# Three graph attention layers: the preparation of index rows and of the first feature table, reordered

## The edit

- The padded copies in DRAM are gone. The end rows of the first and last block are filled in SBUF, by iota on GpSimd for `dst` and by memset on VectorE for `src`; the end windows that lie in the edge list wholly or in part are then loaded over them straight from the input, by GpSimd's queue.
- All other window loads, those of `src` too, are issued by SyncE.
- The features, 125 partitions, are moved as 112 partitions in fifths and 13 partitions apart: one load, and two stores.
- TensorE turns and scores all features ahead of the index work, save for the pair firsts, which stand after the second scoring.
- ScalarE instead of VectorE copies the scores into the table rows, and VectorE instead of ScalarE the features.
- The order of the rest of VectorE's index work is changed, and the transpose of `src` and of the local rows follow the last scoring.

```diff
-    PE_STEPS = ("columns", "x_turned0", "x_turned1", "pair_firsts", "x_turned2", "base_row", "x_scores0", "locals_turned", "flags_summed", "x_turned3",
-                "x_scores1", "x_turned4", "x_scores2", "x_turned5", "src_turned", "x_scores3", "x_turned6", "x_scores4", "node_scores", "bases_spread", "factors_turned")
-    DVE_STEPS = ("rows_cast", "consts_made", "x_vectors", "firsts", "bases_made", "local_rows", "flags_made", "base_row_kept",
-                 "x_scored0", "path_known", "src_cast", "x_scored1", "mask_rows", "x_scored2", "indices_made", "factor_rows", "x_scored3", "x_scored4", "tables_made")
+    PE_STEPS = ("columns", "x_turned0", "x_turned1", "x_turned2", "x_scores0", "x_turned3", "x_scores1", "pair_firsts", "x_turned4", "x_scores2",
+                "x_turned5", "x_scores3", "x_turned6", "x_scores4", "src_turned", "base_row", "locals_turned", "flags_summed",
+                "node_scores", "bases_spread", "factors_turned")
+    DVE_STEPS = ("rows_cast", "consts_made", "x_vectors", "firsts", "bases_made", "local_rows", "flags_made", "src_cast", "mask_rows", "factor_rows",
+                 "indices_made", "base_row_kept", "path_known", "tables_made")
...
     def load_fifth(eng, c):
-        eng.dma_start(XI[:, c * CB:(c + 1) * CB, :], x.rearrange("(p k) c -> p k c", k=BLKS)[:, c * CB:(c + 1) * CB, :]
+        eng.dma_start(XI[0:XT0, c * CB:(c + 1) * CB, :], x[0:XT0 * BLKS, :].rearrange("(p k) c -> p k c", k=BLKS)[:, c * CB:(c + 1) * CB, :]
                       ).then_inc(sem("x_in0" if c < 2 else "x_in1"), 16)
 
-    def load_windows(eng, edges, rows, before, length, first, last, name, pad=0):
-
+    def load_windows(eng, edges, rows, before, length, c, name):
+
+        i0, i1 = max(1, CB * c), min(BLKS - 1, CB * (c + 1))
+        at = STEP * P * i0 - FRONT - before
+        eng.dma_start(rows[(i0 - CB * c) * TB:(i1 - CB * c) * TB, c, :],
+                      bass.AP(edges.tensor, at, [[STEP * P, i1 - i0], [P, TB], [1, length]])).then_inc(sem(name), 16)
+
+    def load_end_windows(eng, edges, rows, before, length, name):
+
+        for i, c in ((0, 0), (BLKS - 1, NCH - 1)):
+            r0 = i % CB * TB
+            starts = [STEP * P * i - FRONT - before + P * t for t in range(TB)]
+            whole = [t for t, at in enumerate(starts) if at >= 0 and at + length <= E]
+            t0, t1 = whole[0], whole[-1] + 1
+            eng.dma_start(rows[r0 + t0:r0 + t1, c, :],
+                          bass.AP(edges.tensor, starts[t0], [[P, t1 - t0], [1, length]])).then_inc(sem(name), 16)
+            t = t0 - 1 if i == 0 else t1
+            e0, e1 = max(0, -starts[t]), min(length, E - starts[t])
+            eng.dma_start(rows[r0 + t:r0 + t + 1, c, e0:e1],
+                          bass.AP(edges.tensor, starts[t] + e0, [[P, 1], [1, e1 - e0]])).then_inc(sem(name), 16)
+
+    def prepare_sp(sp):
+        sp.dma_start(XI[XT0:XP, :, :], x[XT0 * BLKS:N, :].rearrange("(p k) c -> p k c", k=BLKS)).then_inc(sem("x_in0"), 16)
+        load_fifth(sp, 1)
+        for c in range(NCH - 1):
+            load_windows(sp, dst, dR, EXT, RUN, c, "dst_rows")
+        load_fifth(sp, 3)
+        sp.wait_ge(sem("dst_ends_set"), 2)
+        load_windows(sp, dst, dR, EXT, RUN, NCH - 1, "dst_rows")
+        for c in range(NCH - 1):
+            load_windows(sp, src, sR, 0, P, c, "src_rows")
+        sp.wait_ge(sem("src_ends_set"), 2)
+        load_windows(sp, src, sR, 0, P, NCH - 1, "src_rows")
+        table0 = feats[0].rearrange("(p k) c -> p k c", k=BLKS)
         for c in range(NCH):
-            i0, i1 = max(first, CB * c), min(last, CB * (c + 1))
-            if i0 < i1:
-                at = STEP * P * i0 - FRONT - before + pad
-                eng.dma_start(rows[(i0 - CB * c) * TB:(i1 - CB * c) * TB, c, :],
-                              bass.AP(edges.tensor, at, [[STEP * P, i1 - i0], [P, TB], [1, length]])).then_inc(sem(name), 16)
-
-    def pad_ends(eng, edges, padded, front, trail, name):
-
-        eng.dma_start(padded[LEAD:LEAD + 20 * P].rearrange("(p e) -> p e", e=20), edges[0:20 * P].rearrange("(p e) -> p e", e=20)).then_inc(sem(name), 16)
-        eng.dma_start(padded[LEAD + 400 * P:LEAD + E].rearrange("(p e) -> p e", e=77), edges[400 * P:E].rearrange("(p e) -> p e", e=77)).then_inc(sem(name), 16)
-        eng.dma_start(padded[LEAD + E:PADALL].rearrange("(p e) -> p e", p=P), trail).then_inc(sem(name), 16)
-        eng.dma_start(padded[0:LEAD].rearrange("(p e) -> p e", p=P), front).then_inc(sem(name), 16)
-
-    def prepare_sp(sp):
-        load_fifth(sp, 1)
-        load_windows(sp, dst, dR, EXT, RUN, 1, BLKS - 1, "dst_rows")
-        load_fifth(sp, 3)
-        sp.wait_ge(sem("pads_made"), 3)
-        pad_ends(sp, dst, dst_p, lead, padD, "dst_padded")
-        pad_ends(sp, src, src_p, padS[:, 0:LEAD // P], padS, "src_padded")
-        sp.wait_ge(sem("dst_padded"), 64)
-        for i in (0, BLKS - 1):
-            load_windows(sp, dst_p, dR, EXT, RUN, i, i + 1, "dst_rows", LEAD)
-        sp.wait_ge(sem("src_padded"), 64)
-        for i in (0, BLKS - 1):
-            load_windows(sp, src_p, sR, 0, P, i, i + 1, "src_rows", LEAD)
+            sp.wait_ge(sem("X_copied"), c + 1)
+            sp.wait_ge(sem("x_scored"), c + 1)
+            own = slice(c * CB, (c + 1) * CB)
+            sp.dma_start(table0[0:XT0, own, :], X[0:XT0, own, :]).then_inc(sem("feats0_out"), 16)
+            if c >= NCH - 2:
+                rest = slice(0, (NCH - 1) * CB) if c == NCH - 2 else own
+                sp.dma_start(table0[XT0:XP, rest, :], X[XT0:XP, rest, :]).then_inc(sem("feats0_out"), 16)
         sp.wait_ge(sem("dve_made"), dve_count("local_rows"))
         sp.dma_start(dloc_d.rearrange("(c r) e -> r c e", r=CR), dlR).then_inc(sem("prep_rows_out"), 16)
-        for c in range(NCH):
-            sp.wait_ge(sem("X_copied"), c + 1)
-            sp.wait_ge(sem("dve_made"), dve_count(f"x_scored{c}"))
-            sp.dma_start(feats[0].rearrange("(p k) c -> p k c", k=BLKS)[:, c * CB:(c + 1) * CB, :],
-                         X[:, c * CB:(c + 1) * CB, :]).then_inc(sem("feats0_out"), 16)
         sp.wait_ge(sem("dve_made"), dve_count("mask_rows"))
...
+        pool.wait_ge(sem("iotas"), 9)
+        at = -FRONT - EXT
+        pool.iota(dR[0:TB, 0, :], pattern=[[1, RUN]], base=at - 1000, channel_multiplier=P).then_inc(sem("dst_ends_set"), 1)
+        at = STEP * P * (BLKS - 1) - FRONT - EXT - E - P * TB * (CB - 1)
+        pool.iota(dR[0:CR, NCH - 1, :], pattern=[[1, RUN]], base=at + 4000, channel_multiplier=P).then_inc(sem("dst_ends_set"), 1)
+        pool.wait_ge(sem("dst_ends_set"), 2)
+        load_end_windows(pool, dst, dR, EXT, RUN, "dst_end_rows")
+        pool.wait_ge(sem("src_ends_set"), 2)
+        load_end_windows(pool, src, sR, 0, P, "src_end_rows")
         pool.wait_ge(sem("dve_made"), dve_count("indices_made"))
-        pool.wait_ge(sem("feats0_out"), 16 * NCH)
+        pool.wait_ge(sem("feats0_out"), 16 * (NCH + 2))
         gather_block(pool, 0)
...
-        load_windows(act, src, sR, 0, P, 1, BLKS - 1, "src_rows")
         load_fifth(act, 2)
         load_fifth(act, 4)
-        for k in range(7):
+
+        def keep_columns(k):
             n = min(4, BLKS - 4 * k)
             act.wait_ge(sem("pe_prep"), pe_count(f"x_turned{k}"))
             nc.scalar.activation(xT[:, 0, :].rearrange("f (p k) -> f k p", k=BLKS)[:, 4 * k:4 * k + n, :],
                                  ps[5 + k % 2][:, 0:n * XP].rearrange("f (k p) -> f k p", p=XP), ACT.Copy).then_inc(sem("xT_made"), 1)
-            if 2 <= k:
-                c = k - 2
-                nc.scalar.activation(X[:, c * CB:(c + 1) * CB, 0:P], XI[:, c * CB:(c + 1) * CB, :], ACT.Copy).then_inc(sem("X_copied"), 1)
+
+        def keep_x_scores(c):
+            act.wait_ge(sem("pe_prep"), pe_count(f"x_scores{c}"))
+            nc.scalar.activation(X[:, c * CB:(c + 1) * CB, P:P + 4], ps[XBANK[c]][0:XP, 0:4 * CB].rearrange("p (k c) -> p k c", c=4),
+                                 ACT.Copy).then_inc(sem("x_scored"), 1)
+
+        keep_columns(0)
+        keep_columns(1)
+        keep_columns(2)
+        for c in range(NCH - 1):
+            keep_x_scores(c)
+            keep_columns(c + 3)
+        keep_x_scores(NCH - 1)
...
         turn_x(0)
         turn_x(1)
+        turn_x(2)
+        pe.wait_ge(sem("dve_made"), dve_count("x_vectors"))
+        score_x(0)
+        turn_x(3)
+        score_x(1)
         pe.wait_ge(sem("dve_made"), dve_count("firsts"))
         nc.tensor.matmul(ps[4][0:CR, 16:16 + NCH], lhsT=sF, rhs=dfirst, start=True, stop=True).then_inc(sem("pe_prep"), 1)
-        turn_x(2)
+        turn_x(4)
+        score_x(2)
+        turn_x(5)
+        score_x(3)
+        turn_x(6)
+        pe.wait_ge(sem("x_scored"), 2)
+        score_x(4)
+        pe.wait_ge(sem("dve_made"), dve_count("src_cast"))
+        for k in range(NCH):
+            last = nc.tensor.transpose(ps[1][:, k * CR:(k + 1) * CR], sRF[:, k, :], ident[0:CR, 0:CR])
+        last.then_inc(sem("pe_prep"), 1)
```

(85 more changed lines are left out.)

## What the kernel has to compute

```python
def gat(x, src, dst, W, a_src, a_dst, b, concat):
    h = (x @ W).reshape(n, heads, c)
    e = (h * a_src).sum(-1)[src] + (h * a_dst).sum(-1)[dst]
    e = where(e > 0, e, 0.2 * e)
    w = exp(e - segment_max(e, dst)[dst])
    alpha = w / (segment_sum(w, dst)[dst] + 1e-16)
    out = segment_sum(h[src] * alpha[:, :, None], dst)
    return (out.reshape(n, -1) if concat else out.mean(axis=1)) + b

h = x
for W, a_src, a_dst, b, sW, sb in layers:
    h = elu(gat(h, src, dst, W, a_src, a_dst, b, concat) + h @ sW + sb)
out = layernorm(x + h)
```

## Baseline

| | before |
|---|---|
| median of three runs | 1774.04 us (1773.34 to 1775.44) |
| profiled execution, and its span | 1773.72 us, 1772.0 us |
| TensorE matmul, busy | 1250.9 us (71%) |
| GpSimd, busy | 1216.5 us (69%) |
| VectorE, busy | 913.1 us (52%) |
| ScalarE, busy | 382.7 us (22%) |
| share of the chain that ended last | PE 37%, POOL 24%, DVE 14%, DMA 12%, issue 10% |
| mean granted TensorE clock | 0.799 of full speed |
| first gather starts | 52.30 us |

### Profiler output for the unedited kernel

One profiled execution on the slowest core, in us unless ns is written; L12 is line 12 of the kernel. 1 busy time (PEld: TensorE's weight loads), 2 busy tenths in 40 slices (PEclk: granted clock), 3 DMA queues, 4 the chain that ended last, 5 costly groups with the idle time before them and its releaser, 6 DMA issues.

```text
span 1772.0 us, 26649 instructions
## 1 busy us (share of the span) xinstructions
PE 1250.9 (71%) x8446; PEld 1204.0 (68%) x8446; DVE 913.1 (52%) x2592; ACT 382.7 (22%) x1124; POOL 1216.5 (69%) x1263
## 2 busy tenths in 40 slices
PE   5465776777677627787877777882777777787786
PEld 4355666666566526777777777771777777777786
DVE  4454555454555424554544455542566666666664
ACT  2011111111111201221211111220233333333333
POOL 0677777777777267777777777707777777777770
PEclk9987666665766658988889888885889888888889
DMA  3622333333333134454444444414444444444440
GB/s 91 176 64 75 76 77 76 79 79 75 77 77 77 37 101 116 131 131 131 131 128 129 128 129 130 125 39 116 128 133 132 135 131 132 130 133 132 133 119 10
DMA packets 115239, 188.22 MB, mean 106 GB/s; under 512 B 24832, under 2 KB 80050, under 8 KB 115092
## 3 DMA queue, kind: packets, MB, share of 16 engines
q0 software_dynamic: 53248, 139.38, 30.2%
q1 hardware_dynamic: 60539, 45.46, 8.5%
q10 hardware_dynamic: 1305, 1.59, 0.3%
HBM read 175.38 MB, written 10.98 MB: 105 GB/s over the span
## 4 chain that ended last, share of the span: by engine, by line
PE 37%; POOL 24%; DVE 14%; DMA 12%; issue 10%; ACT 1%; SPq 1%; DVEq 1%; POOLq 0%; ACTq 0%
POOL mem L1637 24%; PE ps L1891 23%; DMA mem<-feats,mem 10%; PE ps L1854 2%; DVE mem L2160 2%; PE ps L1913 2%; PE ps L1934 2%; PE ps L1871 2%; DVE mem L2153 2%; PE ps L1863 1%; DVE mem L2155 1%; DVE mem L2142 1%; DVE mem L2124 1%; DVE mem L2140 1%; DVE mem L2128 1%
## 5 line engine op out<-in xcount | busy, mean ns | idle before, releaser
L1637 POOL DMA_INDIRECT mem<-feats,mem x1248 | 1213.8, 973 | 510.2 <-issue 327.5
L1891 PE MATMUL ps<-mem 128*128 128x128 f32 x4900 | 811.6, 329 | 2.0 <-DVE mem L2182 0.6
L1891 PEld LDWEIGHTS ps<-mem 128*128 128x128 f32 x4900 | 751.4, 239 | 5.3 <-issue 0.8
L1715 ACT ACTIVATE mem<-ps 128x160 f32 (+4 forms) x735 | 226.1, 308 | 1001.9 <-PE ps L1891 980.5
L1871 PE MATMUL ps<-mem 128*80 128x48 f32 (+2 forms) x150 | 38.1, 351 | 404.9 <-DVE mem L2131 404.9
L1871 PEld LDWEIGHTS ps<-mem 128*80 128x80 f32 (+2 forms) x150 | 26.6, 234 | 420.0 <-DVE mem L2131 420.0
L2124 DVE TENSOR_TENSOR mem<-mem,ps 128x80 f32<-128x80 f32 (+6 forms) x99 | 20.5, 226 | 340.6 <-DMA mem<-feats,mem 333.6
L2172 DVE TENSOR_TENSOR mem<-mem,ps 128x420 f32<-128x420 f32 (+1 forms) x294 | 181.1, 659 | 9.9 <-PE ps L1880 9.0
L2182 DVE TENSOR_TENSOR mem<-mem,ps 128x4 f32 (+2 forms) x660 | 110.5, 167 | 116.4 <-ACT mem L1715 82.4
L1913 PEld LDWEIGHTS ps<-mem 128*128 128x128 f32 (+1 forms) x1200 | 153.2, 201 | 4.4
L1913 PE MATMUL ps<-mem 128*128 128x64 f32 (+3 forms) x1200 | 151.8, 283 | 0.0
(11 more groups left out here) (141 smaller groups left out, 983.1 us busy)
## 6 DMA issues: line engine op xcount, KB each, us to landing
mem<-feats,mem POOLq DMA_INDIRECT x1248
mem<-dloc_d SPq DMA_DIRECT2D x300, 52.5 KB
mem<-mask_d SPq DMA_DIRECT2D x48, 140.6 KB
mem<-mask_d SPq DMA_DIRECT2D x24, 210.9 KB
feats<-mem SPq DMA_DIRECT2D x24, 131.0 KB
feats<-mem SPq DMA_DIRECT2D x24, 130.0 KB
feats<-mem SPq DMA_DIRECT2D x5, 322.3 KB
mem<-in_x SPq DMA_DIRECT2D x24, 64.0 KB
```

Source lines behind the costliest of these rows:

```text
L1637: pool.indirect_dma_start(out=rows_of(l, B, t, t + 1)[:, 0, :], out_offset=None, in_=feats[l.number], in_offset=bass.IndirectOffsetOnAxis( ...
L1715: nc.scalar.activation(o.rearrange("p (d h) w -> p d h w", h=l.H), i_, ACT.Copy).then_inc(lsem("evacuated"), 1)
L1891: last = nc.tensor.matmul(z[:, d * ZW:(d + 1) * ZW], lhsT=rows_of(l, B, 2 * p + k, 2 * p + k + 1)[:, 0, d * P:(d + 1) * P], rhs=wide_weigh ...
```

## On the chip

Run time went down by 1.1%.

The changed kernel takes 1755.69 us (median of 4 runs, 1748.77 to 1757.85), against 1773.98 us for the kernel before: a ratio of 0.9888, 95% interval 0.9872 to 0.9905. The profiled execution took 1753.78 us, its span 1751.9 us.

What follows compares the result with a forecast made beforehand. The first gather, waiting for the feature table's last store, was taken to set the end: 30.5 us of turning and scoring plus a 5.3 us store start it at about 35.5 us, 16 us earlier, giving 1758 us, range 1752 to 1767.

Steps and rivals of the forecast that it cites:

- An earlier first gather moves the end by as much: First layer, paced by GpSimd's gathers at 1.27 us each: starting 16 us earlier, nearly all of which reaches the end.
- the landing of the last store for the first gather: End of preparation: the store adds 5.3 us or a little less; first gather at about 35.5 us instead of 51.5.
- The change takes the 13.5 us of the detour through DRAM off the path, and that is what lets the features go ahead: Preparation: without the padded copy's 10.5 us write and 3.0 us read back, turning and scoring start without waiting for them.
- The store takes 5.3 us or a little less, and the split is worth no more than that: Last feature-table store: adds 5.3 us after scoring, or a little less with partitions that divide evenly.
- TensorE's sum, ending at 30.5 us: Turning and scoring on TensorE: 13.8 + 12 (five scorings) + 3.7 (four turns) + 1 (waits for copies) = 30.5 us.
- The indices are ready just in time, at about 33 us: Index work before the first gather: ready at about 33 us, its transpose now standing behind all scoring.
- The loads of the end windows through GpSimd's queue as the way to a slower kernel: Late loads stall TensorE until the old gather start, and the two-part store costs more: about 1779 us, chance of slower 0.03.
- the score vectors at 13 us: Start of the new path: score vectors ready at about 13 us, three groups turned and copied by about 13.8 us.

## Review

### Why the prediction was right in its number and wrong in its cause

**The outcome.** The main cause of the 18.3 us is that the first gather starts 17.6 us earlier, and the largest part of that, 7.5 to 8.8 us, comes from moving the features as 112 and 13 partitions instead of 125. The new order of work (all features turned and scored ahead of the index work, and the `src` windows issued by SyncE and no longer by ScalarE ahead of its feature loads) brings 7.2 to 7.6 us, and the padding in SBUF only 1.6 to 2.5 us. The two ways through the kernels between agree (the rows with a plus add to the row above them; the others stand by themselves):

| step | first gather, us | time, us |
|---|---|---|
| kernel before | 52.30 | 1773.15 and 1775.61 beside these runs |
| + SBUF padding | 50.67 | 1770.65 |
| + SBUF padding, new order | 43.51 | 1762.51 |
| + the split: the changed kernel | 34.68 | 1755.69 |
| split alone | 44.80 | 1764.26 |
| split and new order, padding through DRAM | 37.18 | 1755.48 |
| changed kernel with 115 + 10 partitions | 43.44 | 1762.27 |
| changed kernel, only the first gather held back | 49.92 | 1769.04 |

**An earlier first gather moves the end by as much: right.** In the first layer most gathers start 1.25 us after the one before in both traces, and the mean is 1.29 and 1.28 us. The 416 gathers of the first layer end 20.4 us earlier (the last one starts at 567.57 us instead of 587.99), and the profiled execution is 19.9 us shorter. The 2.8 us between 17.6 and 20.4 lie in single gathers that take about 0.25 us longer than the others, here and there in both traces; the changed kernel's runs scatter over 9 us. With nothing but the first gather held back by 15.2 us the time rose by 13.4 us. The forecast took the landing of the last store for the first gather, 35.5 us instead of 51.5; in the kernel before the gather follows 0.8 us behind the landing, at 52.30. Left out on both sides, this does not change the difference.

**The change takes the 13.5 us of the detour through DRAM off the path, and that is what lets the features go ahead: wrong.** This is the step that failed. The detour, the write of the padded copy and its read back, was the longest piece of the old chain, but not its price. With the padding alone moved to SBUF the first gather came 1.6 us earlier, since TensorE's third group of features, behind which all else stood, landed only at 24.1 us. The trace of the kernel before is in line with a feature load that runs as long there: a third of the DMA engines stays busy until 24 us (the rows below). And with the detour put back into the changed kernel the time stayed at 1755.48 us: there the padded rows arrived at 21.2 us, in time for TensorE's queue. Half of what the new order brought came by another way than forecast: with the padding in SBUF and 125 partitions, 3.2 of its 7.2 us are features that are issued earlier and so land at 20.9 us instead of 24.1. One combination is open, the padding in SBUF with the split and the old order; with the split alone the padded rows, taken up at 19.95 us, held up the third turn until 21.45 us, so the padding may be worth more there.

**The store takes 5.3 us or a little less, and the split is worth no more than that: wrong in size.** The prediction gave the split a share of one store. It acts on every feature transfer. With 125 partitions in the changed kernel the load took 15.9 us instead of 9.4, and the landing of the features, not the score vectors, opened the scoring; of the 8.8 us of gather start that the split was worth there, the load has 6.5. From the issue of the last store to the first gather it was 3.9 us in the changed kernel (30.78 to 34.68) against 6.3 in the same kernel with 125 partitions (37.26 to 43.51) and 6.2 in the kernel before; that is the rest of the 8.8 us. The trace of the kernel before had a sign of it. Its busy times for 14 to 26 us (PE, PEld, DVE, ACT, POOL; granted clock, DMA share, GB/s):

```profile
14.00:20.00 6.00, 0.00 (x0) 0.00 (x0) 0.00 (x0) 0.17 (x1) 0.00 (x0) 1.00 0.34 115
20.00:24.00 4.00, 0.00 (x0) 0.00 (x0) 0.00 (x0) 0.00 (x0) 0.00 (x0) 1.00 0.33 111
24.00:26.00 2.00, 0.30 (x2) 0.30 (x3) 0.92 (x2) 0.00 (x0) 0.00 (x0) 1.00 0.06 13
```

All engines wait for transfers until 24 us, and a third of the DMA engines is busy, at 111 to 115 GB/s; from 48 to 52 us, beside other transfers, it is 0.69 of them at 219 GB/s. The Trainium skill states the rule in "DMA: Bandwidth & Descriptors", section "Why a DMA increments its semaphore by 16 and not by 1": a transfer is spread over the largest number of engines up to 16 that divides its slowest dimension other than 1, on both sides. By that rule, 125 and 115 partitions go over 5 engines and 112 over 16; the traces agree, with a share of 0.33 (5.3 of 16) for the first two and 0.75 for the third, and the kernel with 115 + 10 partitions instead of 112 + 13 fell back to 1762.27 us.

**TensorE's sum, ending at 30.5 us: right, with errors that cancel.** The third turn started at 14.46 us and the first scoring at 15.55, some 1.7 us later than assumed, because of the load. Behind it, four of the five scorings took 2.11 us each and not 2.4, 1.1 us less in all five together, and three of the turns 0.93 us and not 1.1, with the short last one 0.6 us less. Scoring ended at 30.49 us. That these cancel is luck.

**The indices are ready just in time, at about 33 us: right.** They were written at 32.95 us, after the last stores were issued. From the indices to the gather it was 1.7 us, 0.5 of them issue; a still earlier store could have gained some 1.2 us at most, by this estimate, before the indices were last.

**The loads of the end windows through GpSimd's queue as the way to a slower kernel: it didn't happen.** They were in SBUF in 4.9 to 6.6 us from issue, and the `dst` rows were taken up at 15.19 us, well before TensorE came to the pair firsts at 20.7.

The prediction's number, 1758 us, was near the measured 1755.69 us because its new path started with the score vectors at 13 us, as if the features were there by then. They were there at 14.4 us, and only thanks to the split, to which the prediction gave next to nothing: the same kernel with 125 partitions had them at 20.9 us and took 1762.51 us. That the number came out so near is therefore in part luck.

### What to carry to other kernels

Before a long wait in the chain is called its price, look for what would end last without it: here the feature load, which let TensorE go on only 2 us sooner than the detour did, hid almost the whole gain of the removed detour, and only the three parts together brought 17.6 us. Give the partition count of every large transfer on the path a multiple of 16, and move the rest apart: 112 + 13 instead of 125 cost two more stores and one more load, and brought 7 to 11 us of the kernel's time; 115 + 10 brought nothing. A DMA share that stays at a simple fraction, such as a third, while the kernel waits for a transfer, is the sign.

### What the runs showed of the hardware

- The write to the padded copy in DRAM, 7.0 KB in two stores beside two small copies, took 10.53 us when the features moved in pieces of 125 partitions and 7.34 us when they moved as 112 + 13: the small write was 3.2 us shorter although only the feature transfers were changed.
- Loads of 115 partitions were no sooner there than loads of 125, although 10 partitions are taken out: the last one that TensorE waited for landed at 21.3 us (issued at 7.29, 14.05 us) and at 20.9 us (issued at 4.95, 15.94 us), against 14.4 us for 112 (issued at 5.01, 9.40 us).
- TensorE's granted clock was 1.00 of full speed, the 2.4 GHz level, throughout the first 52 us of both kernels, also after TensorE had idled for 15.06 us in the kernel before.
